# Gates carried in the scattered rows and applied at the expert's PSUM eviction, in a macaron block on one core

**Trace summary.** The page is one execution under the profiler, slowest core; times in us unless marked ns, Lnnn a source line. Parts: engine busy times, 40 slices in busy tenths (PEclk is TensorE's granted clock), DMA queues, the critical chain, the costliest instruction groups (busy, mean ns, idle before and its releaser), DMA issues.

```text
span 1781.1 us, 33960 instructions
## 1 busy us (share of the span) xinstructions
PE 1467.8 (82%) x9656; PEld 1308.5 (73%) x9657; DVE 1279.9 (72%) x3315; ACT 919.2 (52%) x1435; POOL 831.5 (47%) x992
## 2 busy tenths in 40 slices
PE   1899999979999994788888869999999899999910
PEld 0677777769898984777877857777777698898800
DVE  4678888766666655888999677888887566665557
ACT  3333343426565553888788863333333275555550
POOL 1344444433555553566666544444443345555520
PEclk9899999989999997899999989999999899999965
DMA  8411111134444443111111101111111344444379
GB/s 281 135 52 54 49 49 49 49 108 133 136 144 137 141 145 120 59 48 48 47 47 47 36 0 49 50 49 49 52 52 46 119 131 136 140 144 134 115 249 346
DMA packets 123828, 176.98 MB, mean 99 GB/s; under 512 B 12976, under 2 KB 105144, under 8 KB 123448
## 3 DMA queue, kind: packets, MB, share of 16 engines
q1 hardware_dynamic: 89384, 95.80, 18.8%
q0 software_dynamic: 25920, 71.86, 10.9%
q10 hardware_dynamic: 8448, 8.39, 1.3%
HBM read 95.78 MB, written 86.70 MB: 102 GB/s over the span
## 4 chain that ended last, share of the span: by engine, by line
PE 43%; DVE 25%; issue 13%; POOL 6%; DMA 5%; ACT 4%; SPq 1%; another core or an unknown queue 1%; DVEq 1%; ACTq 0%; POOLq 0%
PE bank L698 13%; PE bank L696 12%; PE bank L697 11%; DVE a_gate_u L1086 4%; PE bank L832 3%; DVE X L1245 3%; PE bank L932 2%; DVE st L967 2%; DVE a_ul L960 2%; DVE a_gate_u L1088 2%; DMA f_yf<-results 2%; DVE a_xtl L960 2%; POOL lists L419 1%; DMA lists<-a_rows,a_slots 1%
## 5 line engine op out<-in xcount | busy, mean ns | idle before, releaser
L430 POOL DMA_INDIRECT results<-b_yb,b_goal x284 | 293.3, 1033 | 288.9 <-DVE b_yb L1211 203.9
L419 POOL DMA_INDIRECT lists<-a_rows,a_slots x256 | 256.1, 1000 | 117.6 <-issue 63.6
L494 ACT ACTIVATE a_uh<-a_gate_u 128x512 fp32r<-128x512 f32 x128 | 77.0, 624 | 270.0 <-PE bank L698 191.0
L960 DVE TENSOR_TENSOR b_htl<-b_hb,b_hth 128x512 fp32r<-128x512 f32 x142 | 98.0, 690 | 125.6 <-ACT b_hth L494 99.3
L696 PE MATMUL bank<-b_xbth,b_w1h 128*128 128x256 f32 x568 | 173.7, 306 | 9.2 <-issue 9.1
L696 PE MATMUL bank<-a_sw2h,a_uh 128*128 128x256 f32 x512 | 153.7, 300 | 23.1 <-DVE a_xtl L960 15.9
L697 PE MATMUL bank<-b_xbtl,b_w1h 128*128 128x256 f32 x568 | 162.7, 287 | 11.2 <-issue 11.1
L698 PE MATMUL bank<-b_xbth,b_w1l 128*128 128x256 f32 x568 | 163.2, 287 | 8.7 <-issue 8.4
L696 PE MATMUL bank<-ew_h,b_hth 128*128 x568 | 165.0, 290 | 3.2 <-issue 2.8
L698 PE MATMUL bank<-ew_h,b_htl 128*128 x568 | 163.0, 287 | 1.8 <-issue 1.8
L697 PE MATMUL bank<-ew_l,b_hth 128*128 x568 | 163.3, 288 | 1.3 <-issue 0.8
(11 more groups left out here) (202 smaller groups left out, 4792.8 us busy)
## 6 DMA issues: line engine op xcount, KB each, us to landing
b_xb<-lists SPq DMA_DIRECT2D x142, 264.0 KB
t_yg<-results SPq DMA_DIRECT2D x32, 512.0 KB, 4.3
f_yf<-results SPq DMA_DIRECT2D x32, 512.0 KB, 10.9
X<-in_L_attn_x SPq DMA_DIRECT2D x16, 512.0 KB, 4.3
out<-X ACTq DMA_DIRECT2D x16, 512.0 KB, 7.1
results<-b_yb,b_goal POOLq DMA_INDIRECT x284
lists<-in_c_fill SPq DMA_DIRECT2D x16, 264.0 KB
w_raw_ew<-in_L_ffn_ew SPq DMA_DIRECT2D x2, 2048.0 KB, 13.8
```

The source lines that it names most:

```text
L419: pool.indirect_dma_start(out=lists, out_offset=bass.IndirectOffsetOnAxis(ap=slots[:, q, k, j:j + 1], axis=0), in_=rows[:, q, j, :], in_of ...
L430: pool.indirect_dma_start(out=results, out_offset=bass.IndirectOffsetOnAxis(ap=goal[:, u, blk:blk + 1], axis=0), in_=YB[:, u % 4, blk, :], ...
L494: return act.activation(o, i, ACT.Copy)
L960: return dve.tensor_tensor(o, v, h.bitcast(F32), ALU.subtract)
```

**Timings so far.**

| what | value |
|---|---|
| time, median of 3 runs | 1778.19 us (1772.27 to 1784.67) |
| the profiled execution | 1783.33 us, span 1781.1 us |
| PE busy | 1467.8 us (82%) |
| VectorE (DVE) busy | 1279.9 us (72%) |
| ScalarE (ACT) busy | 919.2 us (52%) |
| GpSimd (POOL) busy | 831.5 us (47%) |
| chain that ended last | PE 43%, DVE 25%, issue 13%, POOL 6%, DMA 5%, ACT 4% |

**Task.**

```python
x = x + 0.5 * ffn(layernorm(x))
x = x + attn(layernorm(x))
x = x + 0.5 * ffn(layernorm(x))

def ffn(x):                                   # 8 experts, 2 per token
    shared_out = silu(xf @ sw1) * (xf @ sw3) @ sw2
    s = sigmoid(xf @ router_w.T)
    _, topk_idx = top_k(s + router_bias, 2)
    s_sel = take_along_axis(s, topk_idx, axis=1)
    denom = s_sel.sum(axis=1, keepdims=True)
    gates = where(denom > 1e-9, s_sel / (denom + 1e-9), 1.0 / 2)
    comb = einsum('nke,nk->ne', one_hot(topk_idx, 8), gates)
    h = gelu(einsum('nd,edh->neh', xf, ew1))
    y = einsum('neh,ehd->ned', h, ew2)
    return shared_out + einsum('ned,ne->nd', y, comb)

def attn(x):                                  # x = layernorm of the residual stream
    q, k, v = x @ Wq.T, x @ Wk.T, x @ Wv.T
    fk, fq = [rfft(a) / (abs(rfft(a)) + 1e-8) for a in (k, q)]
    return x + irfft(cumsum(fk * rfft(v), axis=-2) * conj(fq))
```

**Patch.** The gate of a token goes into the scattered row, in the column behind its number; GpSimd copies it there, for which it waits for the gates as well as for the places. VectorE therefore calculates the gates ahead of the last hidden product of the step and of the low half, no longer behind them. In the expert stage the loaded block's numbers and gates are copied together, and the eviction of the expert's result from PSUM, one copy of 512 columns, becomes two multiplications of 256 columns by the gate of each row. The additions to X, eight operations for a chunk with the gate as a factor, become two plain additions of 1024 columns.

```diff
--- before.py
+++ after.py
@@ -51,7 +51,7 @@
 HM = NF - 1
 TINY = 1e-30
 
-DVE_A, DVE_T, POOL_T, ACT_T = 84, 36, 20, 8
+DVE_A, DVE_T, POOL_T, ACT_T = 84, 24, 20, 8
 
 
 C_ID, C_TRI, C_ONE, C_RESE, C_RESJ = 0, 128, 256, 384, 416
@@ -219,7 +219,7 @@
         W1 = {h: place("b", f"w1{h}", [P, 3, KD * HR], F32R, where["xth"] + n * 4 * 3 * KD * HR) for n, h in enumerate("hl")}
         HB = place("b", "hb", [P, 2, 2 * HR], F32, where["gate_u"])
         HT = {h: place("b", f"ht{h}", [P, 4, KD, BR], F32R, where[f"u{h}"]) for h in "hl"}
-        goal = place("b", "goal", [P, 12, 2], I32, where["small"])
+        goal = place("b", "goal", [P, 12, 2, 2], I32, where["small"])
         at = [where["xth"] + (6 + i) * 4 * KD * HR for i in range(2)] + [where["sig_t"], where["ul"] + 4 * M * N]
         raw_w = [place("b", f"raw_w{i}", [P, KD, D], F32, at[i]) for i in range(3)]
         raw_fwd = place("b", "raw_fwd", [P, KD, D], F32, at[3])
@@ -409,10 +409,13 @@
                     if inside(s + 1, CH):
                         c, g, q = s + 1, s + (g0 + 1), 1 - par
                         pool.wait_ge(s_slot, g + 1)
+                        pool.wait_ge(s_gated, g + 1)
                         for k in range(TOPK):
                             atleast(pool, s_scat, g * 128 + 64 * k)
                             ch.link(pool.tensor_copy(rows[:, q, :, D:D + 1].bitcast(I32),
                                                      tok[:, bass.ds(c * J + k * TILES, J)].unsqueeze(2)))
+                            ch.link(pool.tensor_copy(rows[:, q, :, D + 1:D + 2],
+                                                     gates[:, k, bass.ds(c * J, J)].unsqueeze(2)))
                             ch.settle()
                             apart(pool)
                             for j in range(J):
@@ -429,13 +432,13 @@
                     for blk in range(2):
                         pool.indirect_dma_start(
                             out=results,
-                            out_offset=bass.IndirectOffsetOnAxis(ap=goal[:, u, blk:blk + 1], axis=0),
+                            out_offset=bass.IndirectOffsetOnAxis(ap=goal[:, u, blk, 0:1], axis=0),
                             in_=YB[:, u % 4, blk, :], in_offset=None).then_inc(s_ysc[u % 4], 16)
 
                 run_steps(pool, step, 0, 12, PAIRS - 11, PAIRS, 12)
 
             pool.wait_ge(s_small, 1)
-            run_steps(pool, steps_a(0), -3, 2, CH - 4, CH, 2, ch, 10)
+            run_steps(pool, steps_a(0), -3, 2, CH - 4, CH, 2, ch, 14)
             phase_b(0)
 
             def attention(s, par, half, meanwhile=None):
@@ -484,7 +487,7 @@
             run_steps(pool, attention, -2, 4, CH - 2, CH, 2, ch, POOL_T)
             step_a = steps_a(1)
             attention(CH, 0, CH // 2, lambda: step_a(-3, 1, -2))
-            run_steps(pool, step_a, -2, 2, CH - 4, CH, 2, ch, 10)
+            run_steps(pool, step_a, -2, 2, CH - 4, CH, 2, ch, 14)
             phase_b(1)
 
 
@@ -1160,12 +1163,11 @@
                         places(s + 1, 1 - par)
                         if isinstance(s, int) and s + 2 == CH:
                             expert_ends()
+                        gate(s + 1)
                         hidden(s + 1, 1)
                     if far:
                         dve.wait_ge(s_xh, s + (g0 + 3))
                         low(XT["l"][:, par], bank[:, 0:2, :], XT["h"][:, par]).then_inc(s_xl, 1)
-                    if nxt:
-                        gate(s + 1)
 
                 dve.wait_ge(s_wlo, 4 + 3 * layer)
                 dve.wait_ge(s_elo, 8)
@@ -1208,9 +1210,14 @@
                     if inside(s - 2, PAIRS):
                         dve.wait_ge(s_yps, s + (p0 - 1))
                         atleast(dve, s_ysc[slot], (q * 3 + ((u + 2) // 4 - 1)) * 32 + YW[slot] * layer)
-                        dve.tensor_copy(YB[:, slot].rearrange("p b d -> p (b d)"), bank[:, 6 + par, :]).then_inc(s_yok, 1)
+                        dve.wait_ge(s_goal, s + (p0 - 1))
+                        apart(dve)
+                        for blk in range(2):
+                            ins = dve.tensor_scalar(YB[:, slot, blk, :], bank[:, 6 + par, blk * D:(blk + 1) * D],
+                                                    goal[:, (u + 10) % 12, blk, 1:2].bitcast(F32), None, ALU.mult)
+                        ins.then_inc(s_yok, 1)
                     if inside(s + 2, PAIRS):
-                        dve.tensor_copy(goal[:, (u + 2) % 12, :], XB[:, slot, :, D].bitcast(I32)).then_inc(s_goal, 1)
+                        dve.tensor_copy(goal[:, (u + 2) % 12, :, :], XB[:, slot, :, D:D + 2].bitcast(I32)).then_inc(s_goal, 1)
 
                 run_steps(dve, step, -2, 12, PAIRS - 11, PAIRS + 2, 12)
 
@@ -1238,18 +1245,10 @@
                 if far:
                     c = s + 2
                     dve.wait_ge(s_yg, c * 32 + 32)
-                    for k in range(TOPK):
-                        for j in range(J):
-                            t = c * J + j
-                            xt = X[:, bass.ds(t, 1), :].rearrange("p a d -> p (a d)")
-                            ins = dve.scalar_tensor_tensor(xt, YG[:, k, j, :], gates[:, k, bass.ds(t, 1)], xt,
-                                                           ALU.mult, ALU.add)
-                            if k == 1 and j == J - 1:
-                                ins.then_inc(s_comb, 1)
-                            else:
-                                ch.link(ins)
-                        if k == 0:
-                            ch.settle()
+                    xc = X[:, bass.ds(c * J, J), :]
+                    ch.link(dve.tensor_tensor(xc, YG[:, 0], xc, ALU.add))
+                    ch.settle()
+                    dve.tensor_tensor(xc, YG[:, 1], xc, ALU.add).then_inc(s_comb, 1)
                     dve.wait_ge(s_comb, c + 1)
                     apart(dve)
                     stats(c, par)
@@ -1322,21 +1321,13 @@
             def last(c, slot, q):
                 dve.wait_ge(s_full, c + 1)
                 dve.wait_ge(s_f[slot], q * 32 + 32)
-                for k in range(TOPK):
-                    for j in range(J):
-                        t = c * J + j
-                        xt = X[:, bass.ds(t, 1), :].rearrange("p a d -> p (a d)")
-                        ins = dve.scalar_tensor_tensor(xt, YF[:, slot, k, j, :], gates[:, k, bass.ds(t, 1)], xt,
-                                                       ALU.mult, ALU.add)
-                        if k == 1 and j == J - 1:
-                            ins.then_inc(s_fc, 1)
-                        else:
-                            ch.link(ins)
-                    if k == 0:
-                        ch.settle()
+                xc = X[:, bass.ds(c * J, J), :]
+                ch.link(dve.tensor_tensor(xc, YF[:, slot, 0], xc, ALU.add))
+                ch.settle()
+                dve.tensor_tensor(xc, YF[:, slot, 1], xc, ALU.add).then_inc(s_fc, 1)
 
             dve.wait_ge(s_xout, 4 * CH)
-            run_steps(dve, last, 0, 4, CH, CH, 4, ch, 28)
+            run_steps(dve, last, 0, 4, CH, CH, 4, ch, 4)
 
 
 # ---- launch: one core; inputs and outputs as the reference has them ----
```

**Effect.** Change in run time: +4.4%.

The kernel after takes 1858.88 us (median of 10 runs, 1852.1 to 1866.5) against 1781.05 us for the kernel before on the same chip: 1.0444 times as long, with a 95% interval of 1.0417 to 1.0471. It is slower by about 78 us. The profiled execution took 1854.31 us, its span is 1852.4 us. Ratios are taken over the fast runs of a kernel, those within 1.5% of its fastest; only the eviction alone, further down, has others, five of its twelve.

A forecast was written before the change was run, and what follows sets the result against it. The prediction took VectorE to set the routing step, TensorE to limit the expert stage, VectorE mostly to hold the attention and DMA the last stage: 1778 + 72 + 2 - 19 - 4 = 1829 us, between 1803 and 1852.

The forecast's parts named there:

- the gain outside the routing stage: Attention, last stage and expert stage: changes of -19, -4 and +2 us in the predicted sum.
- The routing term: Routing stage, both layers: the moved gate calculation delays each step by 2.4 us, 30 x 2.4 = +72 us.
- the wait that the gates used to fill left empty: Routing stage: VectorE's 1.55 us wait for the down projection, where the gates ran, stays idle after the move.
- The later scatter has the longer step to catch up: Routing stage: the scatter, starting later, catches up within the longer step; no time was added for it.
- The attention's -19 us: Attention: two additions of 1024 columns replace eight operations of 836 ns, saving 1 to 2 us per chunk, 16 x 1.2.
- The addition beside GpSimd: Attention: an addition of 1024 columns takes about 3.0 us while GpSimd works, against 1.2 us alone.
- The last stage, put at -4 us: Last stage: it waits mostly for DMA, and its first chunks give -4 us.
- The expert stage's +2 us: Expert stage: the split eviction costs 0.16 us more per pair, but TensorE is the limit, so +2 us.
- The prediction took the down product to be as long as before: Routing stage: TensorE's down projection starts 2.4 us later; no change in its length was counted.
- The rival: Routing stage: gates fill waits for ScalarE, the shadow absorbs the rest, only combinations count: 1753 us; faster by over 1% had 0.04.

The follow-up runs named there:

- the eviction alone: The kernel before with the expert result's eviction as two multiplications of 256 columns by a column of ones; median 1771.68 us, 0.9947 times the kernel before.

**Why the prediction was wrong on the size and right on the cause.**

The prediction was slower, by the gate calculation on VectorE in the routing stage, at 1829 us with a range up to 1852; the measured time is 1858.88 us, 30 us more.

- **The step that failed is the gain outside the routing stage.** The prediction took off 19 us in the attention and 4 in the last stage and added 2 in the expert stage, -21 us together. The changed kernel with its routing stage put back as it was had all of these changes, and took 1.0005 times the time before (0.9978 to 1.0031): nothing came of the 21 us. The routing term was too small by some 6 us, and the time before, over ten runs, is 3 us above the 1778 that the sum starts from.

- **The main cause is the place of the gate calculation.** With nothing changed but the gate calculation moved ahead of the last hidden product and of the low half, the kernel took 1.0443 times the time before, and the whole change 1.0444. With the routing stage of the changed kernel put back as it was, the kernel took 1.0005 times the time before. VectorE runs its program in order: before, the 2.4 us of the gates ran while it had to wait for TensorE's down product anyway; after, they stand ahead of the low half on which that product waits, and the wait behind it has become 4.25 us instead of 1.55. The prediction said this, with the wait that the gates used to fill left empty. That the first two ratios agree so closely is partly an offset: the whole change spends 11 us more in the routing stages than the moved gates alone, and 12 us less in the attention.

- **The routing term, 30 steps of 2.4 us = +72 us, was a little small.** The traces show +85.6 us between the first and the last low halves of the two stages, and 9.5 us less behind them, +76 in all. A step grew from 21.46 to 24.54 us. From the second residual addition to the next low half it takes 18.49 instead of 15.53 us. With only the gate calculation moved it is 18.13: 2.15 for the gate, and about 0.5 because TensorE's later hidden product now makes ScalarE, and behind it VectorE, wait. The prediction had no term for that. The first part of the step, from the low half to that addition, stayed at 6.05 us, before 5.93, but not for the prediction's reason (see TensorE's clock below).

- **"The later scatter has the longer step to catch up" failed in part.** The scatter, the rows' buffer that ScalarE may not rewrite until the scatter has read it, and the work behind it form a loop almost as long as the step. With only the scatter's wait for the gates added to the kernel before, the step became 26.1 us and the kernel 1.0673 times as long. In the changed kernel the longer step does hide most of it: 24.54 us against 24.21 with only the gate calculation moved, and 725.7 against 714.7 us in the two routing stages.

- **The attention's -19 us was too large.** The traces show -12.7 us; the plain additions alone, in the attention and the last stage together, gave 0.9944 times the time before, a gain of 10 us (4 to 16). VectorE saves 6.7 - 4.4 = 2.3 us per chunk, but the attention is shorter by 12.7 / 16 = 0.8 us per chunk: VectorE was not what each chunk waited for all the time. The addition beside GpSimd was put at 3.0 us and took 2.19; with 3.0, eight of 0.836 us against two save only 0.7 us in such a chunk, where the sum took 1.2. The last stage, put at -4 us, gave 1.0: it waits for its loads.

- **The expert stage's +2 us missed something that is not settled.** The longer eviction is not it: with two multiplications by ones in place of the copy the median was 1771.68 us against 1781.04. But the additions' gain of 10 us is no longer there once the factors come out of the loaded rows (1.0005 times, with the routing as before), and the traces show +8.6 us in the expert stages. A single pair of traces does not settle it: from the first copy of the block numbers on, these stages took 568.9, 571.8 and 575.5 us in three kernels that share the program of the expert stage (the kernel before, with the gate calculation moved, and with the scatter's wait added), and 577.5 and 576.7 us in the changed kernel and with its routing put back. What costs time there, if anything does, stays open.

- **TensorE's clock had no term, and the routing term came near by luck as well.** Behind its longer wait TensorE runs the down product at a granted clock of 0.50 for some 3 us. With the gate calculation moved and TensorE's gap filled by matmuls that nobody reads, the clock stayed at 1.00, the step fell from 24.21 to 22.77 us and the kernel from 1.0443 to 1.0162 times the time before: more than half of the loss goes with the fall of the clock. The stretch from the low half to the second residual addition was 4.57 us with the gap filled. It was nearly as long before the change (5.93 us) as after it (6.05), because the kernel before lost about as much there for another reason, which stays open. The prediction took the down product to be as long as before; by these figures one loss of 1.4 us went and another of 1.5 us came.

- **The rival, that waits inside the step would take in the gates and only the additions would count (1753 us), is refuted:** with only the gate calculation moved, the kernel took 1.0443 times the time before. (By the prediction's own terms the rival's time is 1778 - 19 - 4 = 1755 us.) By the traces the terms missed the same way, routing by +4 us, expert stage by +7, attention by +6 and last stage by +3, and the profiled execution was itself 4.6 us below the median: together that carries the time past the range's end at 1852 us.

**What to carry to other kernels.**

Work that fills an engine's wait is free only there: here 2.15 us moved out of such a wait made a step 2.75 us longer, and 1.3 us longer where TensorE was kept busy meanwhile. Before moving it, look for what the engine does until the next such wait: on an engine that runs in order every operation behind the new place moves by its whole length, and the old place stays empty. Look also for loops that do not bind but are nearly as long as the step (here a scatter and the buffer that it reads): a shift of a few microseconds makes them bind. And where a change makes TensorE stand still in each step, look at the granted clock behind the gap: the work there may be on the path, as it was here.

**What the runs showed of the hardware.**

- **The gap of TensorE.** After a wait of 3.13 us in each step TensorE's granted clock fell to 0.50, the 1.2 GHz level, and 256 columns took 0.21 us instead of 0.12. With only the gate calculation moved and the gap filled by 2.8 us of matmuls that nobody reads, the clock stayed at 1.00 and the routing step fell by 1.4 us, from 24.21 to 22.77; the kernel went from 1.0443 to 1.0162 times the time before. The Trainium skill's page "TensorE: Matmul & The Clock Gate", Part 1, says that the clock is granted by how busy the engine has been, with a half and a full level as the two states; the windows of this case show these two.

- **This part of the step was slow before, too.** In the kernel before, the last matmul of that product started at 297.60 us and the residual addition that waits for it at 299.40:

```profile
297.60 0.28 PE L698 MATMUL bank<-a_sw2h,a_ul 128*128 128x256 f32 x1
```

  With the gap filled, the addition started 0.45 us behind the last matmul's start (309.55 and 310.00), and with only the scatter's wait for the gates added to the kernel before, 0.44 us behind it (294.36 and 294.80). So the kernel before lost about 1.4 us there at a recorded clock of 1.00, the changed one 1.5 us at the fallen clock, and the two hide each other in the comparison of before and after. What holds the kernel before there stays open. The gate calculation in VectorE's wait does not explain it by itself, as the kernel with the scatter's added wait has it there too. The Trainium skill's page "Perfetto Trace Analysis", section "Tensor Engine Instruction (MATMUL, LD_WEIGHTS)", says that the ends of matmuls in a profile are computed and not observed; the 1.4 us behind the modelled end may be such a case, and no run here shows it.

- **Two inputs in SBUF beside GpSimd.** An addition of 1024 columns took 2192 ns in most of the attention's chunks and 1225 ns in the last stage, where GpSimd does nothing. The Trainium skill's page "SBUF — State Buffer", section "Who interferes with whom", says that a VectorE instruction with two inputs in SBUF contends with a GpSimd instruction that reads SBUF; the trace agrees, with 1.8 times the time.
